# Halving the last tile's pair transfer and layers, and holding back early one-hots, in a DLRM kernel

## Chip, cores and metric

The kernel runs on one core of a Trainium2 chip. The metric is the device time of one execution in microseconds, lower is better.

## What is computed

The reference is a recommendation model's top: 26 embedding lookups, all pairwise dot products with the dense vector, and three dense layers. Cut to what matters:

```python
e = stack([tbl_f[ids[:, f]] for f in range(26)], axis=1)      # 512 x 26 x 128
combined = concatenate([dense[:, None, :], e], axis=1)         # 512 x 27 x 128
inter = einsum('bnd,bmd->bnm', combined, combined)             # 27 x 27 per sample
z = concatenate([dense, inter[:, triu_i, triu_j]], axis=1)     # 128 + 351
h = concatenate([z, dense], axis=1)                            # 607
h = maximum(h @ W_top1 + b_top1, 0)                            # 512
h = maximum(h @ W_top2 + b_top2, 0)                            # 256
y = h @ W_top3                                                 # 512 x 1
```

Tables have 1000, 1250, 12500 or 125000 rows, all values are float32.

## The kernel before

The 512 samples are four tiles (t) of 128. A tile is four groups of 32 samples (Q = 4, G = 32).

**Hot fields.** The twelve tables of 1000 rows are read whole and looked up by matmul. A table is 8 chunks (c) of 128 rows, split into a high part (ScalarE, `high_part`) and a low part (VectorE, `low_part`, L397 to L407). For each chunk a one-hot matrix of the samples' ids is built and TensorE multiplies both parts with it (`hot`, high at L640, low at L642). Fields go in pairs (p); a step is one chunk of one pair, four matmuls. Pairs 0 to 3 take all 512 samples at once (one-hots of 128x1024 for the two fields), pairs 4 and 5 take the first 256 samples (h = 0), later the second 256 (h = 1). VectorE makes the one-hots of chunks 0 to 6 (`one_hots_made`, L388 to L395), with the low parts between them in one queue, at the chunks that `LOW_BEHIND` lists: for pair 4 after chunks 1 and 2, for pair 5 after chunks 2, 3, 4 and 5. ScalarE makes the rest. A one-hot waits only until its place in the buffer has been used. In the second half's rounds (`step_made`, L418 to L424) VectorE also waits until TensorE has used the step `LEAD` = 4 steps before. After its first four second-half steps VectorE adds two parts of a weight (L430).

**Cold fields.** POOL gathers the rows of the other fourteen tables by indirect DMA (L360), TensorE transposes them (`turn`, L623), four fields at a time.

**The order after the first-half rounds** is written out by hand in the list `work` (L201 to L210), which TensorE, VectorE and ScalarE each walk. Its units are "pick" (a second-half step), "turn", "gram" (pair products of 8 samples of each of the four groups: 32 small matmuls of 27 by 27 columns, L662; GANGS = 4 per tile), "dense", "one" (layer one, four outputs of 128, each a dense matmul at L673 and three over the pairs at L692), "two" (layer two, two outputs, four matmuls each at L703) and "three" (layer three, L711 for tiles 0 to 2, where the weights are the activations and the moving operand has one column; L713 for tile 3, the other way round).

**Pairs.** ScalarE and VectorE copy the products to SBUF (L593, L460), SP and ACT write them to a scratch in HBM (`write`, L276, two DMAs each), wait for all four writes, and read them back with the pairs on the partitions (`repack`, L289, DMAs at L303, four per tile). Layer one of the tile waits for the four repacks. For tile 3 SP issues two of these and ACT two.

**Activations.** VectorE adds the bias and clamps (`layer_kept`, L432 to L447), each layer's outputs alternate between two PSUM banks; layer one of tile 3 has four banks of its own, so that its dense matmuls run ahead of its pairs.

Of the kernel before, what the change touches and what calls it, by code (L numbers as in the profile page):

```python
# [36 lines left out]
def dlrm_tower(nc, ids, hot_ids, dense, hot_tables, tables, w1_in, w2_in, vec_in, scratch, out):  # L37
# [11 lines left out]
    NQ = N * Q  # L49
    R = FULL + SHORT  # L50
    assert D == P and T == 4 and N == 27 and H1 == B and O2 == 2
    assert S % 2 == 0 and all(-(-tables[f].shape[0] // P) == C for f in HOT)
# [58 lines left out]
    with ExitStack() as ctx:  # L111
# [74 lines left out]
        moved_dve = sem("moved_dve")  # L186
        written = [sem(f"written{t}") for t in range(T)]
        repacked = [sem(f"repacked{t}") for t in range(T)]
        w1_ready = sem("w1_ready")
# [8 lines left out]
        def rest(t):  # L198
            return [("two", t, 0), ("two", t, 1), ("three", t, 0)]

        work = []  # L201
        for k in range(0, 2 * GANGS, 2):
# [11 lines left out]
        in_turn = [u for u in layers if u[:2] != ("one", T - 1)]  # L214
        follows = {u: in_turn[n - 2] for n, u in enumerate(in_turn) if n >= 2}

        def layer_bank(kind, t, o):
            if (kind, t) == ("one", T - 1):
                return turned[o][:].rearrange("d k b -> d (k b)")[:, 0:P] if o < 2 else gram[o - 2][:, 0:P]
            return acc[in_turn.index((kind, t, o)) % 2][:, 0:P]  # L220

# [43 lines left out]
        def gram_place(g):  # L265

            t, k = divmod(g, GANGS)
            return gram_s[:, t % 2, :, SPAN * k:SPAN * k + SPAN]

# [5 lines left out]

        def write(queue, t, samples):  # L276

            queue.wait_ge(moved_act, GANGS // 2 * (t + 1))
            queue.wait_ge(moved_dve, GANGS // 2 * (t + 1))
            for s in samples:  # L280
                queue.dma_start(scratch[t, s], gram_s[G * s:G * s + G, t % 2, :, :].rearrange("p m g -> p (m g)")
                                ).then_inc(written[t], 16)

        def every(t, apart, first, count, units):

            flat = scratch[t].rearrange("s n x -> s (n x)")[:, first * G:(first + apart * count) * G]
            return flat.rearrange("s (n x) -> n s x", n=count)[:, :, 0:units * G]

        def repack(queue, t, parts):  # L289

            queue.wait_ge(written[t], 16 * Q)
            if t >= 2:

                queue.wait_ge(acc_ready, acc_number["one", t - 2, O1 - 1] + 1)
            for part in parts:
                if part == 0:
                    to = pairs[0:FULL, t % 2, :, :]
                    src = every(t, APART, 1, FULL, 3)
                else:
                    c = part - 1  # L300
                    to = pairs[FULL:R, t % 2, :, c * G:c * G + G]
                    src = every(t, N + 1, diagonal_at(FULL, c, N), SHORT, 1)
                queue.dma_start(to, src).then_inc(repacked[t], 16)  # L303

# [3 lines left out]
        def _(sp):  # L308
# [31 lines left out]
            sp.wait_ge(acc_kept, acc_number["three", T - 2, 0] + 1)  # L340
            sp.dma_start(out[0:P * (T - 1), :].rearrange("(p t) o -> p (t o)", t=T - 1), y[:]).then_inc(out_written, 16)
# [24 lines left out]
        def _(dve):  # L366
# [64 lines left out]

            def layer_kept(kind, t, o):  # L432
                n = acc_number[kind, t, o]
                dve.wait_ge(acc_ready, n + 1)
                if n == 0:

                    dve.wait_ge(rest_landed, 32)
                if kind == "three":
                    if t < T - 1:
                        last = nc.vector.tensor_copy(y[:, t:t + 1], layer_bank(kind, t, o)[:, 0:1])  # L440
                    else:
                        last = nc.vector.tensor_copy(y_last[:], layer_bank(kind, t, o)[0:1, :])
                else:
                    to, bias = (h1, o) if kind == "one" else (h2, O1 + o)
                    last = nc.vector.tensor_scalar(to[:, t % 2, o, :], layer_bank(kind, t, o), vec[:, bias:bias + 1], 0.0,  # L445
                                                   ALU.add, ALU.max)
                last.then_inc(acc_kept, 1)  # L447
# [6 lines left out]
            def pairs_moved(t, k):  # L454
                g = GANGS * t + k
                dve.wait_ge(gram_ready, g + 1)
                if k == 1 and t >= 2:

                    dve.wait_ge(written[t - 2], 16 * Q)
                nc.vector.tensor_copy(gram_place(g), gram_bank(g)).then_inc(moved_dve, 1)  # L460

            for kind, t, i in work:
                if kind == "pick":
# [6 lines left out]
                elif kind in ("one", "two", "three"):  # L470
                    layer_kept(kind, t, i)

        @block.scalar
        def _(act):
# [112 lines left out]
            def pairs_moved(t, k):  # L587
                g = GANGS * t + k
                act.wait_ge(gram_ready, g + 1)
                if k == 0 and t >= 2:  # L590

                    act.wait_ge(written[t - 2], 16 * Q)
                nc.scalar.activation(gram_place(g), gram_bank(g), ACT.Copy).then_inc(moved_act, 1)  # L593

            for kind, t, i in work:
# [12 lines left out]
        def _(pe):  # L608
# [56 lines left out]

            def dense_part(t, o):
                if (t, o) == (0, 0):

                    pe.wait_ge(w1_ready, 1)
                if t == T - 1 and o >= 2:  # L670

                    pe.wait_ge(moved_dve if o % 2 else moved_act, GANGS // 2 * t + 1)
                nc.tensor.matmul(layer_bank("one", t, o), w1[:, 0, o * P:o * P + P], dense_t[:, t * P:t * P + P],  # L673
                                 start=True, stop=False)

            def layer(kind, t, o):
                oc = slice(o * P, o * P + P)
                bank = layer_bank(kind, t, o)
                if (kind, t, o) in in_turn[:2]:

                    pe.wait_ge(hot_kept, kept_at[S - 1, 1])
                if (kind, t, o) in follows:

                    pe.wait_ge(acc_kept, acc_number[follows[kind, t, o]] + 1)
                if kind == "one":
                    if t < T - 1:
                        dense_part(t, o)
                    if o == 0:

                        pe.wait_ge(repacked[t], 16 * REPACKS)  # L690
                    for c in range(3):
                        last = nc.tensor.matmul(bank, w1[0:R, 2 + c, oc],  # L692
                                                pairs[:, t % 2, :, c * G:c * G + G],
                                                start=False, stop=(c == 2))
                elif kind == "two":
# [3 lines left out]
                    for c in range(O1):  # L699
                        if o == 0:  # L700

                            pe.wait_ge(acc_kept, acc_number["one", t, c] + 1)
                        last = nc.tensor.matmul(bank, w2[:, c, oc], h1[:, t % 2, c, :],  # L703
                                                start=(c == 0), stop=(c == O1 - 1))
                else:
                    for c in range(O2):

                        pe.wait_ge(acc_kept, acc_number["two", t, c] + 1)
                        ends = vec[:, O1 + O2 + c:O1 + O2 + c + 1]
# [15 lines left out]
            for s, c, h in picks:  # L725
# [3 lines left out]
                if s % 2 and (s // 2, c) in BEHIND:  # L729
                    turn(*divmod(BEHIND[s // 2, c], NG))  # L730
            for kind, t, i in work:
                if kind == "pick":
# [6 lines left out]
                elif kind == "dense":  # L739
                    dense_part(t, i)  # L740
                elif kind in ("one", "two", "three"):
                    layer(kind, t, i)

# [63 lines left out]
```

## Time and profile before

| what | us |
|---|---|
| median of 3 runs | 105.7 |
| lowest, highest | 104.79, 106.08 |
| the profiled execution | 104.8 |
| its span in the trace | 103.0 |
| TensorE busy (PE, of the span) | 97.4 |
| VectorE, ScalarE, GpSimd busy | 65.2, 43.5, 59.3 |

In the profile PE is TensorE's matmul side and PEld its weight loads; DVE is VectorE, ACT ScalarE, POOL GpSimd, SP SyncE. Matmuls overlap in the records: the duration of one is longer than the spacing from one to the next. Times of rows are counted from the start of the span.

### The profile page before, as it was taken

What the parts mean: (1) busy time and instruction counts of PE and PEld (TensorE: products, weight loads), DVE (VectorE), ACT (ScalarE), POOL (GpSimd) and SP (SyncE); (2) the same over time, 40 slices, a digit from 0 to 9 for tenths busy, and PEclk for the clock granted to TensorE, in tenths of its full rate; (3) what the DMA queues carried; (4) which work ended last, traced back from release to release, by engine and by line L of the source; (5) the groups of instructions that cost most, each with busy time, mean ns of one, the idle gap of its engine ahead of it and who ended that gap; (6) DMA issues with size and microseconds to landing.
All of it is one profiled execution on the core that took longest, in us unless ns stands there. A gap on an engine that the chain in (4) does not pass through costs nothing.

```text
span 103.0 us, 3583 instructions
## 1 busy us (share of the span) xinstructions
PE 97.4 (95%) x1560; PEld 87.9 (85%) x1560; DVE 65.2 (63%) x133; ACT 43.5 (42%) x73; POOL 59.3 (58%) x63
## 2 busy tenths in 40 slices
PE   4989999999999999899999999999999995999992
PEld 4956788888888889899999999999999894999990
DVE  4499999999999998994283311851244631232442
ACT  3699996999839629997121112001010010100000
POOL 3177877777777877887777777777777000000000
PEclk9999999999999999999999999999999999999999
DMA  2999999976827992221222743754226400143000
GB/s 63 318 314 321 407 392 377 329 252 146 336 86 212 441 373 74 61 51 25 57 51 57 229 109 73 200 117 105 57 61 221 94 7 0 32 153 70 1 0 0
DMA packets 8246, 16.15 MB, mean 157 GB/s; under 512 B 4388, under 2 KB 4391, under 8 KB 7975
## 3 DMA queue, kind: packets, MB, share of 16 engines
q1 hardware_dynamic: 5776, 11.30, 32.5%
q0 software_dynamic: 1792, 3.67, 13.8%
q10 hardware_dynamic: 662, 0.95, 2.5%
q8 instruction: 12, 0.20, 0.8%
q14 instruction: 4, 0.02, 0.1%
HBM read 14.15 MB, written 1.77 MB: 155 GB/s over the span
## 4 chain that ended last, share of the span: by engine, by line
PE 55%; POOL 27%; issue 9%; DMA 6%; DVE 1%; ACTq 1%
POOL rows L360 27%; PE gram L662 16%; PE acc L692 8%; PE acc L703 7%; PE acc L640 4%; PE acc L642 4%; PE turned L623 3%; DMA ids_i<-in_ids 3%; PE acc L673 3%; DMA rows<-in_tbl,ids_i 3%; PE turned L640 2%; PE turned L642 2%; PE turned L692 1%; PE gram L692 1%; PE acc L711 1%
## 5 line engine op out<-in xcount | busy, mean ns | idle before, releaser
L360 POOL DMA_INDIRECT rows<-in_tbl,ids_i x56 | 58.4, 1043 | 20.1 <-issue 16.8
L394 DVE TENSOR_SCALAR one_hot<-ids_bc,row_of 128x512 fp32r<-128x512 int16 (+1 forms) x55 | 32.9, 628 | 2.2 <-PE turned L642 1.6
L640 PE MATMUL turned<-one_hot,table_hi 128*128 128x512 f32 (+1 forms) x64 | 21.1, 349 | 0.4 <-DVE one_hot L394 0.4
L640 PE MATMUL acc<-one_hot,table_hi 128*128 128x512 f32 (+1 forms) x64 | 20.9, 345 | 0.0
L642 PE MATMUL turned<-one_hot,table_lo 128*128 128x512 f32 (+1 forms) x64 | 20.4, 337 | 0.0
L642 PE MATMUL acc<-one_hot,table_lo 128*128 128x512 f32 (+1 forms) x64 | 20.3, 337 | 0.0
L662 PE MATMUL gram<-vecs_t 128*27 128x27 f32 x1024 | 17.3, 227 | 1.3 <-issue 1.2
L662 PEld LDWEIGHTS gram<-vecs_t 128*27 128x27 f32 x1024 | 16.0, 150 | 2.6 <-issue 1.5
L406 DVE TENSOR_TENSOR table_lo<-table,table_hi 128x512 fp32r<-128x512 f32 (+1 forms) x28 | 16.6, 601 | 0.4 <-ACT table_hi L530 0.4
L593 ACT ACTIVATE gram_s<-gram 128x216 f32<-128x216 f32 x8 | 2.8, 354 | 30.3 <-PE gram L662 30.3
L640 PEld LDWEIGHTS turned<-one_hot,table_hi 128*128 128x128 f32 x64 | 12.1, 189 | 2.8 <-DVE one_hot L394 1.0
L460 DVE COPY gram_s<-gram 128x216 f32<-128x216 f32 x8 | 3.1, 383 | 17.6 <-PE gram L662 17.6
L445 DVE TENSOR_SCALAR h<-acc,vec 128x128 f32<-128x128 f32 x20 | 7.0, 351 | 10.9 <-PE acc L692 5.9
L640 PEld LDWEIGHTS acc<-one_hot,table_hi 128*128 128x128 f32 x64 | 12.1, 189 | 1.3
L642 PEld LDWEIGHTS acc<-one_hot,table_lo 128*128 128x128 f32 x64 | 12.1, 190 | 1.2
L642 PEld LDWEIGHTS turned<-one_hot,table_lo 128*128 128x128 f32 x64 | 12.1, 189 | 1.2
L692 PE MATMUL acc<-pairs,w 117*128 117x128 f32 x72 | 10.0, 275 | 0.0
L692 PEld LDWEIGHTS acc<-pairs,w 117*128 117x128 f32 x72 | 9.0, 191 | 0.0
L496 ACT ACTIVATE h<-ids_bc,row_of 128x1024 f32<-128x1024 int16 (+1 forms) x9 | 8.6, 959 | 0.1
L530 ACT ACTIVATE table_hi<-table 128x1024 fp32r<-128x1024 f32 x8 | 8.1, 1052 | 1.0 <-DMA table<-in_hot 1.0
L703 PE MATMUL acc<-h,w 128*128 128x128 f32 x64 | 8.1, 277 | 0.0
L506 ACT ACTIVATE one_hot<-h 128x1024 fp32r<-128x1024 f32 (+1 forms) x9 | 7.8, 866 | 0.1
(53 smaller groups left out, 81.6 us busy)
## 6 DMA issues: line engine op xcount, KB each, us to landing
table<-in_hot SPq DMA_DIRECT2D x10, 512.0 KB, 5.9
w<-in_W_top SPq DMA_DIRECT2D x1, 1280.0 KB, 7.1
table<-in_hot SPq DMA_DIRECT2D x4, 256.0 KB, 3.5
ids_bc<-in_hot_ids SPq DMA_DIRECT2D x1, 1024.0 KB, 9.2
rows<-in_tbl,ids_i POOLq DMA_INDIRECT x56, 4.1
scratch<-gram_s SPq DMA_DIRECT2D x8, 108.0 KB, 2.1
scratch<-gram_s ACTq DMA_DIRECT2D x8, 108.0 KB, 2.3
pairs<-scratch SPq DMA_DIRECT2D x4, 156.0 KB
```

Of the source, the lines that this page charges most:

```text
L360: pool.indirect_dma_start(rows[:, t % RINGS, COLD.index(f), :], None, tables[f], bass.IndirectOffsetOnAxis(ap=ids_i[:, t, f:f + 1].bitcast ...
L394: nc.vector.tensor_scalar(two_of_hots(2 * p, c, h), ids_bc[:, 2 * p:2 * p + 2, hot_samples(h)], row_of[:, c:c + 1], None, ALU.is_equal).th ...
L406: nc.vector.tensor_tensor(table_lo[:, s % SPLITS, cs, :], table[:, s % TABLES, cs, :], table_hi[:, s % SPLITS, cs, :], ALU.subtract).then_ ...
L445: last = nc.vector.tensor_scalar(to[:, t % 2, o, :], layer_bank(kind, t, o), vec[:, bias:bias + 1], 0.0, ALU.add, ALU.max)
L496: nc.scalar.activation(square[:, :, hot_columns(s, h)], ids_bc[:, s:s + 2, hot_samples(h)], ACT.Square, scale=-1.0, bias=row_of[:, c:c + 1 ...
L506: nc.scalar.activation(two_of_hots(s, c, h), square[:, :, hot_columns(s, h)], ACT.Relu, scale=-1.0, bias=1.0).then_inc(hot_act, 1)
L530: nc.scalar.activation(table_hi[:, s % SPLITS, :, :], table[:, s % TABLES, :, :], ACT.Copy).then_inc(hi_ready, 1)
L640: nc.tensor.matmul(hot_bank(s, h), table_hi[:, s % SPLITS, c, :], picked, start=(c == 0), stop=False)
L642: nc.tensor.matmul(hot_bank(s, h), table_lo[:, s % SPLITS, c, :], picked, start=False, stop=(c == C - 1)).then_inc(hot_used, 1)
L662: last = nc.tensor.matmul(gram[k][G * s:G * s + N, i * N:i * N + N], one, one, start=True, stop=True)
L692: last = nc.tensor.matmul(bank, w1[0:R, 2 + c, oc], pairs[:, t % 2, :, c * G:c * G + G], start=False, stop=(c == 2))
L703: last = nc.tensor.matmul(bank, w2[:, c, oc], h1[:, t % 2, c, :], start=(c == 0), stop=(c == O1 - 1))
```

## The change

1. Tile 3 is treated in two halves of its gangs: after gangs 0 and 1, and after 2 and 3, a half is written to scratch and repacked by itself. A half has 16 samples of each group, 64 in all. The dense matmuls, layer one and layer two of tile 3 are issued for each half on 64 columns; layer three is issued once, for all 128. Semaphores for writes and repacks are split likewise. ScalarE's queue issues its repacks of both halves after both of its writes.
2. In `work` the four gangs of tile 3 no longer follow each other: layer three of tile 1 and the first output of layer one of tile 2 stand between the second and the third. The layers of the first half stand between those of tile 2.
3. The one-hots of the first-half rounds of pairs 4 and 5 also wait until TensorE has used the step four before.
4. The host puts the last tile's outputs in the other order.

```diff
-        work += [("gram", 3, k) for k in range(GANGS)] + [("three", 1, 0)] + one(2)
-        work += [("dense", T - 1, o) for o in range(O1)] + rest(2)[:2] + one(3)[:1] + rest(2)[2:] + one(3)[1:] + rest(3)
+        work += [("gram", 3, 0), ("gram", 3, 1)] + [("three", 1, 0), ("one", 2, 0)] + [("gram", 3, 2), ("gram", 3, 3)] + one(2)[1:]
+        work += last_dense(0) + rest(2)[:2] + last_one(0) + rest(2)[2:] + last_two(0)
+        work += last_dense(1) + last_one(1) + last_two(1) + [("three", T - 1, 0)]
...
-        def write(queue, t, samples):
+        def write(queue, t, samples, half=None):
 
-            queue.wait_ge(moved_act, GANGS // 2 * (t + 1))
-            queue.wait_ge(moved_dve, GANGS // 2 * (t + 1))
+            gangs = GANGS * t + (GANGS if half is None else GANGS // 2 * (half + 1))
+            queue.wait_ge(moved_act, gangs // 2)
+            queue.wait_ge(moved_dve, gangs // 2)
...
             for t in range(T):
-                write(sp, t, (0, 1))
-                repack(sp, t, (0, 1) if t == T - 1 else range(REPACKS))
+                for half in halves_of[t]:
+                    write(sp, t, (0, 1), half)
+                    repack(sp, t, range(REPACKS) if half is None else (0, 1), half)
...
                     s, was = place_before(2 * p, h)
                     dve.wait_ge(hot_used, used_at[s + 1, c, was])
+                if h == 0:
+                    n = C * (p - WHOLE) + c - LEAD
+                    dve.wait_ge(hot_used, used_at[2 * (WHOLE + n // C) + 1, n % C, 0 if n >= 0 else None])
...
-                    if i == GANGS - 1:
+                    if t < T - 1 and i == GANGS - 1:
                         write(act, t, (2, 3))
-                        if t == T - 1:
-                            repack(act, t, (2, 3))
+                    if t == T - 1 and i % 2:
+                        write(act, t, (2, 3), i // 2)
+            for half in halves_of[T - 1]:
+                repack(act, T - 1, (2, 3), half)
...
+                samples = dense_t[:, t * P:t * P + P]
+                if half is not None:
+                    samples = samples.rearrange("d (s g) -> d s g", s=Q)[:, :, GH * half:GH * half + GH]
+                nc.tensor.matmul(layer_bank("one", t, o, half)[:, columns_of(half)], w1[:, 0, o * P:o * P + P], samples,
                                  start=True, stop=False)
...
-                        last = nc.tensor.matmul(bank, w1[0:R, 2 + c, oc],
-                                                pairs[:, t % 2, :, c * G:c * G + G],
+                        last = nc.tensor.matmul(bank[:, columns], w1[0:R, 2 + c, oc],
+                                                pairs_of(t, half)[:, :, c * wide:c * wide + wide],
                                                 start=False, stop=(c == 2))
...
-                        last = nc.tensor.matmul(bank, w2[:, c, oc], h1[:, t % 2, c, :],
+                        last = nc.tensor.matmul(bank[:, columns], w2[:, c, oc], h1[:, t % 2, c, columns],
                                                 start=(c == 0), stop=(c == O1 - 1))
```

Here `halves_of[t]` is `(None,)` for tiles 0 to 2 and `(0, 1)` for tile 3; `last_dense(h)`, `last_one(h)` and `last_two(h)` list the four, four and two units of a half; `columns_of(half)` is a slice of 64 columns, `GH` is 16.

## Rows read from the trace of the kernel before

**Rows 1.** The page: busy time by engine, and TensorE's granted clock in 40 slices.

```profile
PE 97.4 (95%) x1560; PEld 87.9 (85%) x1560; DVE 65.2 (63%) x133; ACT 43.5 (42%) x73; POOL 59.3 (58%) x63
PEclk9999999999999999999999999999999999999999
```

**Rows 2.** The waits: who waited, for whom, total us, times, longest.

```profile
PE gram L662 <- issue: 1.2, 1, 1.2
...
PE gram L623 <- DMA rows<-in_tbl,ids_i: 0.3, 1, 0.3
```

**Rows 3.** The chain that ended last, its end: start us, us, what.

```profile
93.59 1.79 PE acc L703 x16
95.37 0.67 PE turned L692 x6
...
100.36 0.36 DVE h L445
```

**Rows 4.** Timeline of TensorE's weight loads, 88.4 to 89.6: start us, us, what.

```profile
88.41 0.52 PEld L711 LDWEIGHTS acc<-vec,h 128*128 128x128 f32 x4
88.85 0.30 PEld L673 LDWEIGHTS acc<-dense_t,w 128*128 128x128 f32 x2
89.07 0.64 PEld L692 LDWEIGHTS acc<-pairs,w 117*128 117x128 f32 x5
```

**Rows 5.** Windows of the pair products (L662): us, PE busy, clock, DMA share, GB/s.

```profile
57.40:59.48 2.08, 2.08 (x128) 1.00 0.74 234
...
73.16:75.50 2.34, 2.34 (x128) 1.00 0.18 46
83.30:88.41 5.11, 3.90 (x256) 1.00 0.03 6
```

**Rows 6.** Timeline of VectorE, 26 to 64 us.

```profile
36.77 2.85 DVE L394 TENSOR_SCALAR one_hot<-ids_bc,row_of 128x512 fp32r<-128x512 int16 x7
40.00 0.69 DVE L406 TENSOR_TENSOR table_lo<-table,table_hi 128x512 fp32r<-128x512 f32 x1 [0.37 <-ACT table_hi L530]
40.61 0.48 DVE L394 TENSOR_SCALAR one_hot<-ids_bc,row_of 128x512 fp32r<-128x512 int16 x1
...
47.65 1.51 DVE L394 TENSOR_SCALAR one_hot<-ids_bc,row_of 128x512 fp32r<-128x512 int16 x3 [1.33 <-PE turned L642]
```

**Rows 7.** Timeline of TensorE, 36.5 to 56 us.

```profile
37.04 0.39 PE L642 MATMUL acc<-one_hot,table_lo 128*128 128x512 f32 x1
...
39.13 0.28 PE L640 MATMUL turned<-one_hot,table_hi 128*128 128x256 f32 x1
...
41.36 0.28 PE L642 MATMUL turned<-one_hot,table_lo 128*128 128x256 f32 x1
...
43.28 0.28 PE L642 MATMUL acc<-one_hot,table_lo 128*128 128x256 f32 x1
...
45.19 0.28 PE L642 MATMUL acc<-one_hot,table_lo 128*128 128x256 f32 x1
...
47.33 0.28 PE L642 MATMUL turned<-one_hot,table_lo 128*128 128x256 f32 x1
```

**Rows 8.** Timeline of POOL, 26 to 50 us.

```profile
33.53 1.02 POOL L360 DMA_INDIRECT rows<-in_tbl,ids_i  x1 [0.31 <-issue]
...
36.31 1.45 POOL L360 DMA_INDIRECT rows<-in_tbl,ids_i  x1 [0.30 <-issue]
```

**Rows 9.** Timeline of ScalarE's queue, 88 to 95 us.

```profile
91.86 1.33 ACTq L303 DMA_DIRECT2D pairs<-scratch  x2
```

**Rows 10.** Windows of the whole core: us, busy by engine (x count), clock, DMA share, GB/s.

```profile
93.30:94.30 1.00, 1.00 (x11) 1.00 (x10) 0.00 (x0) 0.00 (x0) 0.00 (x0) 1.00 0.56 136
94.30:95.30 1.00, 1.00 (x11) 1.00 (x10) 0.35 (x1) 0.00 (x0) 0.00 (x0) 1.00 0.01 1
```

**Rows 11.** Groups by line and form: busy us, mean ns, idle before.

```profile
L445 DVE TENSOR_SCALAR h<-acc,vec 128x128 f32<-128x128 f32 x20 | 7.0, 351 | 10.9 <-PE acc L692 5.9 <-PE acc L703 5.0
...
L440 DVE COPY y<-acc 128x1 f32<-128x1 f32 x3 | 0.5, 154 | 0.2 <-PE acc L711 0.2
```

More of the change, by code:

```diff
@@ L50, in dlrm_tower @@
     R = FULL + SHORT
+    GH = G // 2
+    halves_of = {t: (None,) if t < T - 1 else (0, 1) for t in range(T)}
     assert D == P and T == 4 and N == 27 and H1 == B and O2 == 2
@@ L186, in dlrm_tower @@
         moved_dve = sem("moved_dve")
-        written = [sem(f"written{t}") for t in range(T)]
-        repacked = [sem(f"repacked{t}") for t in range(T)]
+        written = {(t, half): sem(f"written{t}_{half or 0}") for t in range(T) for half in halves_of[t]}
+        repacked = {(t, half): sem(f"repacked{t}_{half or 0}") for t in range(T) for half in halves_of[t]}
         w1_ready = sem("w1_ready")
@@ L199, in rest, with last_dense, last_one, last_two @@
             return [("two", t, 0), ("two", t, 1), ("three", t, 0)]
+        def last_dense(h):
+            return [("dense", T - 1, o, h) for o in range(O1)]
+        def last_one(h):
+            return [("one", T - 1, o, h) for o in range(O1)]
+        def last_two(h):
+            return [("two", T - 1, o, h) for o in range(O2)]
         work = []
@@ L284, in every @@
[L284 to L291, printed above, removed]
+                src = gram_s[G * s:G * s + G, t % 2, :, :].rearrange("p m g -> p (m g)")
+                if half is None:
+                    to = scratch[t, s]
+                else:
+                    src = src[:, N * GH * half:N * GH * (half + 1)]
+                    to = scratch[t, s].rearrange("n x -> (n x)").rearrange("(h n x) -> h n x", h=2, n=G)[half]
@@ new lines, in write, with every, pairs_of @@
+                queue.dma_start(to, src).then_inc(written[t, half], 16)
+        def every(t, half, apart, first, count, units):
+            wide = G if half is None else GH
+            at = first * wide + (G * N * GH * half if half else 0)
+            flat = scratch[t].rearrange("s n x -> s (n x)")[:, at:at + apart * count * wide]
+            return flat.rearrange("s (n x) -> n s x", n=count)[:, :, 0:units * wide]
+        def pairs_of(t, half):
+            if half is None:
+                return pairs[:, t % 2, :, :]
+            both = pairs[:, t % 2, :, :].rearrange("r s x -> r (s x)")
+            return both[:, 3 * Q * GH * half:3 * Q * GH * (half + 1)].rearrange("r (s x) -> r s x", s=Q)
@@ L292, in repack, with columns_of @@
+        def columns_of(half):
+            return slice(0, P) if half is None else slice(Q * GH * half, Q * GH * (half + 1))
+        def repack(queue, t, parts, half=None):
+            queue.wait_ge(written[t, half], 16 * Q)
             if t >= 2:
-                queue.wait_ge(acc_ready, acc_number["one", t - 2, O1 - 1] + 1)
+                queue.wait_ge(acc_ready, acc_number["one", t - 2, O1 - 1, None] + 1)
+            wide = G if half is None else GH
             for part in parts:
                 if part == 0:
-                    to = pairs[0:FULL, t % 2, :, :]
-                    src = every(t, APART, 1, FULL, 3)
+                    to = pairs_of(t, half)[0:FULL]
+                    src = every(t, half, APART, 1, FULL, 3)
@@ L299, in repack @@
                 else:
                     c = part - 1
-                    to = pairs[FULL:R, t % 2, :, c * G:c * G + G]
-                    src = every(t, N + 1, diagonal_at(FULL, c, N), SHORT, 1)
-                queue.dma_start(to, src).then_inc(repacked[t], 16)
+                    to = pairs_of(t, half)[FULL:R, :, c * wide:c * wide + wide]
+                    src = every(t, half, N + 1, diagonal_at(FULL, c, N), SHORT, 1)
+                queue.dma_start(to, src).then_inc(repacked[t, half], 16)
@@ L430, in _, with layer_kept @@
             nc.vector.tensor_tensor(w1[:, 0, :], w1[:, 0, :], w1[:, 1, :], ALU.add).then_inc(w1_ready, 1)
-            def layer_kept(kind, t, o):
-                n = acc_number[kind, t, o]
+            def layer_kept(kind, t, o, half):
+                n = acc_number[kind, t, o, half]
+                columns = columns_of(half)
                 dve.wait_ge(acc_ready, n + 1)
@@ L444, in layer_kept @@
                     to, bias = (h1, o) if kind == "one" else (h2, O1 + o)
-                    last = nc.vector.tensor_scalar(to[:, t % 2, o, :], layer_bank(kind, t, o), vec[:, bias:bias + 1], 0.0,
-                                                   ALU.add, ALU.max)
+                    last = nc.vector.tensor_scalar(to[:, t % 2, o, columns], layer_bank(kind, t, o, half)[:, columns],
+                                                   vec[:, bias:bias + 1], 0.0, ALU.add, ALU.max)
                 last.then_inc(acc_kept, 1)
@@ L457, in pairs_moved @@
                 if k == 1 and t >= 2:
-                    dve.wait_ge(written[t - 2], 16 * Q)
+                    dve.wait_ge(written[t - 2, None], 16 * Q)
                 nc.vector.tensor_copy(gram_place(g), gram_bank(g)).then_inc(moved_dve, 1)
-            for kind, t, i in work:
+            for kind, t, i, half in work:
                 if kind == "pick":
@@ L470, in _ @@
                 elif kind in ("one", "two", "three"):
-                    layer_kept(kind, t, i)
+                    layer_kept(kind, t, i, half)
         @block.scalar
@@ L590, in pairs_moved @@
                 if k == 0 and t >= 2:
-                    act.wait_ge(written[t - 2], 16 * Q)
+                    act.wait_ge(written[t - 2, None], 16 * Q)
                 nc.scalar.activation(gram_place(g), gram_bank(g), ACT.Copy).then_inc(moved_act, 1)
-            for kind, t, i in work:
+            for kind, t, i, half in work:
                 if kind == "pick" and i == C - 1:
@@ L730, in _ @@
                     turn(*divmod(BEHIND[s // 2, c], NG))
-            for kind, t, i in work:
+            for kind, t, i, half in work:
                 if kind == "pick":
@@ L739, in _ @@
                 elif kind == "dense":
-                    dense_part(t, i)
+                    dense_part(t, i, half)
                 elif kind in ("one", "two", "three"):
-                    layer(kind, t, i)
+                    layer(kind, t, i, half)
 def kernel(**inputs):
```

43 lines of the change are left out of this document (26 added, 17 removed).

## Prediction

> **What bounds the kernel now.** I read the page first. TensorE is busy for 97.4 of 103.0 us, at the full granted clock in all forty slices, and no other engine passes 65 [rows 1]. Then the waits by engine: what TensorE waited for once its long stretches ran is two pieces, 1.2 us inside the pair products with no releaser named, and 0.3 for gathered rows [rows 2]. Last the chain of waits over its end: from the pair products of tile 3 on it is TensorE without a break, a chain of layer pieces in the order of the work list [rows 3]. So the kernel is bounded by TensorE's instruction stream. A change pays by shortening that stream or by closing one of the small gaps; whatever adds to it is paid in full.
>
> **Part A: the last tile in halves, on TensorE.** In program counts, tile 3 has 4 dense matmuls, 12 of layer one and 8 of layer two: 24. Each f32 matmul stands in the trace as two matmul instructions and two weight loads (the 12 of layer one: x12 on turned and x12 on gram), so 48 instructions of each kind. The change issues them twice, each on 64 moving columns: 96. Layer three is issued once, as before.
>
> What does one cost at 64 columns? No row has that form, but both sides of it are there. With 128 columns: six in 0.67 us and sixteen in 1.79 us [rows 3], 0.112 us each. With one moving column and the same 128x128 weights (layer three of tiles 0 to 2): four weight loads start at 88.41 and the next group's at 88.85, which is 0.110 us each, and the dense group's two then take 0.22 [rows 4]. The pace is thus 0.11 us at 1 and at 128 moving columns. The duration of one row says nothing on pace (they overlap). I take 0.112 at 64 as well: what sets it is something that both ends share, and that is the load of 128 weight columns. So A costs 48 x 0.112 = **+5.4 us**. The other bound is a price that scales with moving columns, 0.056, and a cost of 0; nothing in the rows is near it. Above, a little more (0.12, the pace of the 256-column hot matmuls: sixteen from 43.28 to 45.19 [rows 7]) would make 96 x 0.12 - 5.4 = +6.1.
>
> The Trainium skill has a rule on either side, both on the page TensorE: Matmul & The Clock Gate. "LDWEIGHTS (loading the stationary operand)" prices a weight load by its columns, over 1.2: 107 ns for 128, whatever moves, which makes A 96 x 0.107 - 5.4 = +4.9. It speaks against this change and the one-column rows of [rows 4] agree. "Back-to-back issue gap" prices an isolated matmul by moving columns, over 2.4; doubled for the two passes that an f32 instruction seems to make, 64 columns would be some 58 ns, and by that A costs almost nothing. That is the rival below.
>
> **Part B: the order of the pair products.** Now the four gangs of tile 3 run back to back from 83.30 to 88.41: 5.11 us of which TensorE is busy 3.90. A pair of gangs takes 2.08 in tile 1 and 2.34 in tile 2, where other work stands between pairs [rows 5]. The change puts layer three of tile 1 and a quarter of layer one of tile 2 between the pairs; that work is only moved. If each pair takes tile 2's 2.34, B gives 5.11 - 4.68 = 0.43; at tile 1's 2.08 it gives 0.95; if the gap stays, 0. I take tile 2, the nearest in place: **-0.4 us**.
>
> **Part C: one-hots held back.** The first-half rounds (p 4 and 5, hot fields 8 to 11) have VectorE make 14 one-hots of 128x512, with 6 low parts of the tables in the same queue. Seven one-hots run without pause in 36.77 to 39.62, 0.40 apart, up to round p 5, c 2, while TensorE is in round p 4 [rows 6, 7]. So the new wait binds. Its price is in what stands behind it: low parts, which TensorE needs.
>
> The release is the second field's low matmul, four steps earlier. The same hold in the second half shows the delay: VectorE starts at 47.65, TensorE's releasing matmul at 47.33, so 0.32 from start to start [rows 6, 7]. In round p 4 this hurts nobody: c 3 waits for the last matmul of p 3 (37.04 + 0.39), is made by about 38.05, and is used at 39.13 [rows 7]; low parts of fields 8 and 9 are done by 37.7 and needed at 39.97.
>
> In round p 5 it does. One-hot c 2 waits for step 6 of p 4, whose low matmul starts at 41.36 [rows 7]; it starts at 41.68 instead of 39.2. Then in queue order, with 0.40 per one-hot and 0.60 per low part (40.00 to 40.61) [rows 6]: low part of field 10 from 42.08, one-hot c 3 from 42.68, low part of field 11 from 43.08, there at 43.76. Before, it started at 41.00. TensorE wants it at 43.28 [rows 7]: +0.5. Next, c 4 waits for that same matmul, now at 43.76, so it starts at 44.08; then low part two of field 10 (44.48), c 5 (45.08), low part two of field 11 (45.48, there at 46.16). TensorE wants that at 45.19, with the 0.5 at 45.67 [rows 7]: +0.5 more. The rest of the queue (c 6, four one-hots of the second half, the sum of the weights) then runs from 46.16 to about 48.9; c 6 is needed at 46.9, the second half's first at 47.9, and the next held step after 51, so no third stall. C costs **+1.0 us**.
>
> A gain stands against it: a gather on POOL takes 1.45 us where VectorE writes one-hots back to back, 1.02 elsewhere [rows 8]; spread out, the rows may land 0.3 sooner and the 0.3 wait at 42.45 goes [rows 2]. In my sum that is swallowed, since the low part of field 11 comes at 43.76 either way. Bounds: -0.3 (only the gain) to +1.5 (each step of VectorE's queue 0.1 slower).
>
> **Part D: the transfers.** Writes of tile 3 go from 4 to 8, repacks from 4 to 8, on SP and ACT. Times here include C's 1.0. The first half's gangs end near 86.6, its write is issued 0.56 later (as 88.41 to 88.97), and the second's gangs end near 90.2. ACT's share of the first repack is queued behind its second write: 90.8 + 0.8, so 91.6, and lands in 2.5 (issued 91.86, DMA share 0.56 until 94.30 and 0.01 after [rows 9, 10]): 94.1. TensorE asks for it after the rest of layer one of tile 2 (2.7), four dense halves (0.9) and layer two of tile 2 (1.8): 95.6. SP's second write stands behind its first repack, until some 91; second repack issued by 94.5, landed by 97, wanted at 101.4. Both hidden: **0**. In the kernel before the margin is 0.8 (94.3 against 95.1), so the change relieves a wait that doesn't exist. If the first repack took 2 us more, 0.5 would show.
>
> **Part E: the end.** The second half's four activations of layer one have 0.67 us of TensorE between them, as now; layer two's first three chunks cover the fourth. The six more VectorE operations fall in its idle time. The last one on the path is 128x64 instead of 128x128: 351 ns against 154 for a copy of one column [rows 11], so half way, **-0.1** (0 to -0.2).
>
> **Sum.** +5.4 - 0.4 + 1.0 + 0 - 0.1 = +5.9 us. The profiled execution took 104.8 us (span 103.0 and 1.8 around it): 110.7, span 108.9. It lies 0.9 under the median of 105.7 and at the lowest of the three; from the median the sum gives 111.6. I put the forecast between, at **111.1**.
>
> **Rivals.**
> 1. The hold costs nothing, because VectorE catches up or rows land sooner, and the gap in the pair products goes wholly: 5.4 - 0.95 - 0.3 - 0.1 = +4.05, 109.7 from the median. For it: TensorE has 0.3 of wait there anyway. Against: the low part of field 11 comes at 43.76 even then. Chance 0.2.
> 2. The hold or the transfers cost more: VectorE's queue at +1.5, gap kept, 0.12 per matmul, which is 6.1 + 1.5 = +7.6, 113.3 from the median. For it: two low parts are late already and each is behind waits. Against: nothing else that VectorE does grows. Chance 0.1.
> 3. On the other side, not slower: TensorE's price follows the moving columns. The place is the 96 halved matmuls, the price 0.056, A is 0, and the rest is -0.4 + 1.0 - 0.1 = +0.5: 106.2 from the median. It decides from the pace: under 0.073 us for each halved matmul ((5.4 + 2.1 - 0.5) / 96) the kernel stays within 2%, under 0.051 it is faster. For it: no row has 64 columns, and the pair products, 27 columns on either side, pass at 0.016 each (128 in 2.08 [rows 5]), so issuing is not the limit. Against: one moving column cost 0.110 with 128 weight columns. Chance 0.05. The skill's issue-gap formula, cited above, would give this time.
> The forecast itself has 0.65.
>
> **Range and chances.** Main case: A 5.4 to 6.1, B 0 to -0.95, C 0.3 to 1.3, E -0.1, so +4.7 to +7.3, from either anchor 109.5 to 113.0, its upper ends unlikely together. It takes in most of rival 1; rival 3 and the tail of 2 are left out. I give 109.2 to 112.6. A measurement of this kernel can tell about 2%, 2.1 us. Faster by more 0.01, within 0.05, slower 0.94.
>
> **What would show it.** Layer one and two of tile 3, half by half, must show 24 layer-one instructions in about 2.7 us for each half; 1.4 would be rival 3. Between the pairs of gangs no gap over 0.3. On TensorE near 43.3 and 45.7 waits for table_lo, released by VectorE, 1.0 together; none means C is wrong. No TensorE wait for the repacks. The prediction is wrong as a whole if the stretch from the last pair products to the end grows by less than 3 us.

## The result and the profile after

The changed kernel takes 110.79 us (median of four runs, 109.83 to 110.98) against 105.47 for the kernel before in the same session: a ratio of 1.0488, 95% interval 1.0395 to 1.058. It is slower by some 5 us. (A median here is over all executions of a kernel; a ratio leaves out those over 1.5% above the fastest of the same kernel.) The span of the profiled execution went from 103.0 to 108.8.

The page of the changed kernel, busy time and TensorE's clock, beside [rows 1]:

```profile
PE 103.8 (95%) x1608; PEld 94.4 (87%) x1608; DVE 67.3 (62%) x139; ACT 43.5 (40%) x73; POOL 59.5 (55%) x63
PEclk9999999999999999999999999999999999999999
```

There are 48 more matmul instructions and 48 more weight loads, and TensorE is busy 6.4 us longer, at the same clock. It is as full as before; its stream got longer.

The waits of the changed kernel, beside [rows 2]:

```profile
PE acc L689 <- DVE table_lo L450: 1.0, 2, 0.6
...
PE gram L709 <- issue: 0.6, 1, 0.6
```

The wait for rows is gone, two waits for a low part have come, and the gap with no releaser is 0.6 instead of 1.2 and has moved: it now lies in tile 2's products (at 76.97). The first wait for a low part, in the timelines of TensorE and VectorE of the changed kernel:

```profile
43.20 0.67 DVE L450 TENSOR_TENSOR table_lo<-table,table_hi 128x512 fp32r<-128x512 f32 x1
43.93 0.39 PE L689 MATMUL acc<-one_hot,table_lo 128*128 128x256 f32 x1 [0.55 <-DVE table_lo L450]
44.43 0.52 DVE L438 TENSOR_SCALAR one_hot<-ids_bc,row_of 128x512 fp32r<-128x512 int16 x1 [0.55 <-PE acc L689]
```

The chain that ended last in the changed kernel, from tile 3's first pair products, beside [rows 3]:

```profile
85.08 1.97 PE gram L709 x109
87.04 0.54 PE acc L767 x4
...
88.58 1.91 PE gram L709 x106
90.49 0.42 PE acc L726 x2
...
96.04 1.29 PE turned L748 x12
97.33 1.34 PE gram L748 x12
98.67 0.39 PE acc L767 x4
99.06 1.84 PE acc L759 x16
100.90 0.45 PE turned L726 x4
101.35 0.45 PE gram L726 x4
101.79 1.34 PE turned L748 x12
103.13 1.34 PE gram L748 x12
104.47 1.80 PE acc L759 x16
106.27 0.02 issue
106.30 0.30 DVE h L490
```

Layer one of a half (L748) is 24 instructions in 2.6 to 2.7 us and layer two (L759) 16 in 1.8, what all 128 samples cost before: sixteen in 1.79, six in 0.67 [rows 3]. Each stands there twice.

The windows of the pair products of tile 3, beside [rows 5]:

```profile
85.08:86.97 1.89, 1.89 (x128) 1.83 (x128) 1.00 0.03 9
88.51:90.42 1.91, 1.91 (x128) 1.83 (x128) 1.00 0.40 111
```

3.80 us for the four gangs instead of 5.11, without a gap.

From these and the timelines of both kernels the 5.8 us of span can be laid out by place. Start of the second half's hot rounds: 48.38 against 46.89, +1.5. From there to tile 3's products: 36.7 against 36.4, +0.3 (the gap of 0.6 in tile 2 lies here). Those products: -1.3. TensorE's other work from their first pair to layer three of tile 3 (1.54 between the pairs, and 90.42 to 106.19): 17.31 against 11.84, +5.5. The end: 2.6 against 2.75, -0.1.

### The profile page after: what moved, and what is told of

Read it like the earlier page. It is cut to its first block, busy times and chain, and to the rows that moved or that the text cites. A ratio compares the mean times of both kernels' runs of the same rounds, so it can differ in the third digit from the quotient of the medians.

```text
span 108.8 us, 3712 instructions
## 1 busy us (share of the span) xinstructions
PE 103.8 (95%) x1608; PEld 94.4 (87%) x1608; DVE 67.3 (62%) x139; ACT 43.5 (40%) x73; POOL 59.5 (55%) x63
## 4 chain that ended last, share of the span: by engine, by line
PE 91%; DVE 4%; issue 2%; POOL 1%; DVEq 0%; POOLq 0%
PE gram L709 15%; PE turned L687 10%; PE acc L689 10%; PE turned L689 10%; PE acc L687 10%; PE acc L759 8%; PE acc L748 7%; PE turned L670 3%; PE acc L726 3%; PE gram L748 2%; PE turned L748 2%; PE gram L670 2%; DVE one_hot L438 2%; DVE table_lo L450 2%; PE gram L780 2%
## 5 line engine op out<-in xcount | busy, mean ns | idle before, releaser
L438 DVE TENSOR_SCALAR one_hot<-ids_bc,row_of 128x512 fp32r<-128x512 int16 (+1 forms) x55 | 33.8, 636 | 3.3 <-PE acc L689 1.6
L490 DVE TENSOR_SCALAR h<-acc,vec 128x128 f32<-128x128 f32 (+1 forms) x22 | 7.5, 340 | 12.2 <-PE acc L759 6.0
L759 PE MATMUL acc<-h,w 128*128 128x128 f32 (+1 forms) x80 | 10.1, 277 | 0.0
L748 PE MATMUL acc<-pairs,w 117*128 117x128 f32 x72 | 10.0, 275 | 0.0
L759 PEld LDWEIGHTS acc<-h,w 128*128 128x128 f32 x80 | 9.4, 192 | 0.0
L748 PEld LDWEIGHTS acc<-pairs,w 117*128 117x128 f32 x72 | 9.0, 191 | 0.0
```

What stands on the lines that cost most here:

```text
L490: last = nc.vector.tensor_scalar(to[:, t % 2, o, columns], layer_bank(kind, t, o, half)[:, columns], vec[:, bias:bias + 1], 0.0, ALU.add, ...
L748: last = nc.tensor.matmul(bank[:, columns], w1[0:R, 2 + c, oc], pairs_of(t, half)[:, :, c * wide:c * wide + wide], start=False, stop=(c == 2))
L759: last = nc.tensor.matmul(bank[:, columns], w2[:, c, oc], h1[:, t % 2, c, columns], start=(c == 0), stop=(c == O1 - 1))
```

## Experiments

Each ran on the same chip as runs of the kernel before; ratios are to those, with 95% intervals.

**1. The layers whole again.** Everything of the change stays, but tile 3's layers are issued once on 128 columns:

```diff
-        work += last_dense(0) + rest(2)[:2] + last_one(0) + rest(2)[2:] + last_two(0)
-        work += last_dense(1) + last_one(1) + last_two(1) + [("three", T - 1, 0)]
+        work += [("dense", T - 1, o) for o in range(O1)] + rest(2)[:2] + one(3)[:1] + rest(2)[2:] + one(3)[1:] + rest(3)
```

The waits and the order of the columns in the matmuls' operands follow from it and are cut here.

> The changed kernel with the dense part, layer one and layer two of tile 3 issued once on 128 columns in the order of the kernel before; transfers in halves, the split gangs and the hold stay. Theory: 48 matmul instructions fewer at 0.112 us, 5.4 us less than the changed kernel: 110.8 - 5.4 = 105.4, which with the hold's 1.0 and the gained gap is about the kernel before; the pairs have landed by 95.6 and are wanted at 95.9, so a wait for them is 0 to 0.5. Rival (the layers in halves are not what costs): more than 108.

105.78 us, ratio 1.0041 (0.9999 to 1.0083): 5.0 less than the changed kernel by the medians, 4.7 by the ratios, span 104.0 instead of 108.8. The end of it, by the chain that ended last:

```profile
96.15 0.91 PE turned L754 x6
97.06 0.34 PE acc L773 x4
97.40 0.78 PE turned L754 x6
98.18 1.34 PE gram L754 x12
99.52 1.84 PE acc L765 x16
```

Its waits show what was given back:

```profile
PE turned L754 <- DMA pairs<-scratch: 0.7, 1, 0.7
```

48 instructions at 0.112 are 5.4, less 0.7 for a wait on the repack that the long layers had hidden. The halved layers are the cost, nearly all of it. The transfers in halves are not: they are still in this kernel, as is the hold, which alone has ratio 1.010 (experiment 3a).

**2. What sets the price of a matmul.** Three kernels on the kernel before, tile 3's dense, layer-one and layer-two matmuls once, on fewer columns:

```diff
-                                                pairs[:, t % 2, :, c * G:c * G + G],
+                                                pairs[:, t % 2, :, c * G:c * G + wide // Q],
...
-                        last = nc.tensor.matmul(bank, w2[:, c, oc], h1[:, t % 2, c, :],
+                        last = nc.tensor.matmul(bank[0:tall, 0:wide], w2[:, c, oc], h1[:, t % 2, c, 0:wide],
```

with `oc` cut to `tall` weight columns; `wide, tall` is (64, 128), (128, 64) and (64, 64). The dense matmuls, the banks and VectorE's activations of tile 3 are cut likewise. These kernels leave out half, half and three quarters of that tile's layers; only their times are of use.

> The kernel before, with tile 3's dense, layer-one and layer-two matmuls issued once on 64 moving columns and 128 weight columns; half of that tile's samples are left out. Theory (the load of 128 weight columns sets the pace): spacing 0.11 us as with 128 moving, time unchanged at 105.5. Rival (the moving columns set it): spacing 0.056, 48 x 0.056 = 2.7 less, 102.8.

> The kernel before, with the same matmuls of tile 3 on 64 weight columns and 128 moving columns; half of the outputs of both layers are left out. If both sides bound the pace at 128 columns: spacing 0.11, time unchanged. If the weight load alone does: 0.056 and 2.7 less.

> The kernel before, with the same matmuls of tile 3 on 64 weight columns and 64 moving columns; three quarters of the work of these layers are left out. Theory: only with both sides halved does the pace halve: spacing 0.056 to 0.06 and some 2.7 less, unless VectorE's activations (0.28 each) or the repack end last then. Rival (a fixed price for each instruction of about 0.11): unchanged.

The twelve layer-one instructions on the banks called gram, in the chain of each kernel. 128 weight columns, 64 moving:

```profile
98.00 1.34 PE gram L695 x12
```

64 weight columns, 128 moving:

```profile
98.43 1.31 PE gram L695 x12
```

64 and 64:

```profile
99.46 0.70 PE gram L695 x12
```

So 0.112, 0.109 and 0.058 us for each, against 0.112 for 128 and 128 [rows 3]. In these four forms the pace is that of the slower side, at 128 by 128 both sides are equally slow, and halving one of them gives nothing; a fixed price for each instruction would have left the last at 0.11. The first kernel's time says the same: ratio 1.0035 (0.9973 to 1.0096), with half of the columns left out; the second took 105.92 in one run. This pace of the moving side holds for the f32 operands of the layers alone: the hot matmuls, whose one-hots and low parts VectorE writes as fp32r [rows 6], move 256 columns at 0.12 [rows 7].

The third had one run, 105.69 us, span 103.9, where the pace alone would make it some 2.6 faster (48 x 0.054). Tile 3's products already start 0.9 late, at 84.15 instead of 83.30, with waits for gathered rows (1.2 instead of 0.3). Windows of the whole core (the columns as in [rows 10]) show where the rest went:

```profile
86.00:88.00 2.00, 0.62 (x46) 0.50 (x40) 0.38 (x1) 0.00 (x0) 0.00 (x0) 1.00 0.00 0
88.00:90.00 2.00, 2.00 (x102) 1.95 (x103) 0.38 (x1) 0.35 (x1) 0.00 (x0) 1.00 0.04 8
90.00:92.00 2.00, 2.00 (x11) 2.00 (x11) 0.29 (x2) 0.00 (x0) 0.00 (x0) 0.51 0.60 166
92.00:94.00 2.00, 2.00 (x14) 2.00 (x13) 0.57 (x2) 0.00 (x0) 0.00 (x0) 0.63 0.23 74
94.00:96.00 2.00, 2.00 (x22) 1.81 (x21) 0.70 (x2) 0.00 (x0) 0.00 (x0) 1.00 0.36 80
```

The granted clock, the third number from the end, is 0.51 in the window from 90, the lower level of 1.2 GHz; the trace has that level from 90.06 to 93.47. It came two microseconds after a stall of 1.4 in the pair products, in which TensorE did nothing. Eleven instructions passed in 2 us instead of about eighteen. Half speed for 3.4 us costs some 1.7. With 0.2 more in the gap that is all that the shorter layers gained: from tile 3's products to the end it is 19.75 us, and 19.7 in the kernel before.

The fall doesn't belong to this kernel. The other kept traces have none ahead of their last 0.5 us, but the mean granted clock of each execution is on record, and 0.984 or less, a fall of that size or more, stands at 16 of the 76 executions of kernels in which the four gangs of tile 3 follow each other (11 of 55 of the kernel before, 3 of 10 with 64 moving columns, once with the hold alone, and here). Of the 54 executions of kernels with the gangs parted none has less than 0.997; on one chip it is 7 of 23 against none of 26. So the fall goes with the order of the gangs, and perhaps with the stall in them (experiments 4 and 5); that the stall causes it isn't shown, as most executions with one kept their clock.

**3a. The hold alone, and the change without it.**

```diff
+                if h == 0:
+                    n = C * (p - WHOLE) + c - LEAD
+                    dve.wait_ge(hot_used, used_at[2 * (WHOLE + n // C) + 1, n % C, 0 if n >= 0 else None])
```

added to the kernel before, and taken out of the changed one.

> The kernel before with the wait in the first-half one-hots and nothing else. Theory: two waits of TensorE for table_lo, 1.1 together, and the second half starts 1.5 later: 105.5 + 1.5 = 107.0. Rival (earlier rows pay it back): 105.5, with the wait for rows before pair 5 gone.

> The changed kernel without the wait in the first-half one-hots. Theory: the second half's first hot matmul started at 48.38 us against 46.89 before, so the hold costs 1.5; without it that start is at 46.9 again, no wait of TensorE for table_lo, and the time is 110.8 - 1.5 = 109.3 (ratio to before about 1.035). Rival: the time is lost elsewhere and the hold is free: 110.8.

The hold alone: 106.16 us, ratio 1.010 (1.0043 to 1.0157). Waits of TensorE in that kernel:

```profile
PE acc L645 <- DVE table_lo L409: 1.2, 3, 0.5
```

Its second half starts at 48.49 instead of 46.89, but tile 3's products at 84.54 instead of 83.30, and the span grows by 1.3. Without the hold the changed kernel took 109.9 us, ratio 1.0455 (1.0392 to 1.0518), an interval that overlaps the changed kernel's: 0.9 less by the medians, 0.3 by the ratios. Its span is 107.5, 1.3 less. It has the start back (46.80), and then the waits show a floor behind it:

```profile
PE turned L667 <- DMA rows<-in_tbl,ids_i: 1.2, 1, 1.2
```

This is the last group's transpose, at 82.45. POOL's last gather is issued at 79.17 there, 78.95 before, 79.23 in the changed kernel: POOL doesn't follow TensorE's delay. A delay of TensorE before that point is partly absorbed by it, and so is a gain. The kernel before already ran close to this floor: there the same transpose starts at 82.07, 3.1 after the gather's issue; without the hold it is 3.3. Both expectations had 1.5. What reaches the end is 1.1 by the ratio of the hold alone (0.5 to 1.7 by its interval) and 1.3 of span in both pairs, of which the second holds the changed kernel's gap of 0.6 in tile 2, missing without the hold.

**3b. The hold, with the low parts ahead of it.**

```diff
-    LOW_BEHIND.update({WHOLE - 1: (0, 1, 3, 4, 5, 6), WHOLE: (1, 2), WHOLE + 1: (2, 3, 4, 5)})
+    LOW_BEHIND.update({WHOLE - 1: (0, 1, 3, 4, 5, 6), WHOLE: (1, 2, 6, 6), WHOLE + 1: (2, 3)})
```

> The changed kernel with the low parts of fields 10 and 11 moved ahead in VectorE's queue: the first two right after pair 4's last one-hot, the other two after chunks 2 and 3 of pair 5; the hold stays. Theory (the hold costs only by the low parts queued behind it): no wait of TensorE for table_lo, the second half starts at 46.6 to 46.9 instead of 48.4; as in the kernel without the hold some of it is lost to rows near 82, so 110.8 - 1.0 = 109.8. Rival (the one-hots themselves come too late): waits for one_hot in place of table_lo, 110.8.

109.89 us, ratio 1.0423 (1.0355 to 1.0491), span 107.6: the same as taking the hold out. The waits:

```profile
PE turned L687 <- DVE one_hot L438: 0.3, 1, 0.3
PE acc L687 <- DVE one_hot L438: 0.3, 1, 0.3
PE acc L689 <- DVE table_lo L450: 0.2, 1, 0.2
```

The low parts' waits fell from 1.0 to 0.2, with the hold in place, so it costs mainly by what is queued behind it. Not wholly: the 0.3 on acc, at 45.34, is for a held one-hot, as the rival had it in part (the 0.3 on turned is at the kernel's beginning). The start of the second half, 47.49, is later than the expected 46.9 since already pair 4 began 0.5 later in this execution (38.07 against 37.55); from there it took 9.4 us, against 10.8 in the changed kernel and 9.2 without the hold.

**4. The gap in the pair products.** The changed kernel with its four gangs together, and the kernel before with them parted (by layer three of tile 1 and one output of layer one of tile 2, or by layer three alone):

```diff
-        work += [("gram", 3, k) for k in range(GANGS)] + [("three", 1, 0)] + one(2)
+        work += [("gram", 3, 0), ("gram", 3, 1)] + [("three", 1, 0), ("one", 2, 0)] + [("gram", 3, 2), ("gram", 3, 3)] + one(2)[1:]
```

This is the edit of the second; the first has it backwards, and the third moves `("three", 1, 0)` alone.

> The changed kernel with the four gangs of tile 3 back to back again. Theory: the gap returns, the four gangs take 5.1 and the time is 110.8 + 1.3 = 112.1. Rival: the gap doesn't depend on the order; four gangs take 3.8 and the time is 110.8.

> The kernel before with layer three of tile 1 and the first output of layer one of tile 2 between the second and third gang of tile 3, and the last tile whole. Theory: the gap of 1.2 inside the pair products belongs to four gangs back to back, so the two pairs take 1.9 each, as in the changed kernel, and 1.3 is gained; but the repacked pairs of tile 3 landed only 0.8 before their use, so half of that comes back as a wait for the repack: 105.5 - 0.8 = 104.7. Rival: the gap has nothing to do with the order and stays, 105.5.

> The kernel before with only layer three of tile 1 (0.45 us) between the second and third gang of tile 3. Theory: even so little work removes the gap, 1.2 gained in the pair products, and since less work is moved ahead of the last gang, the wait for the repack is shorter than with the larger filler: 105.5 - 0.9 = 104.6. Rival: the gap needs more filler and stays, 105.5.

Together again: 111.5 us, ratio 1.0628 (1.0583 to 1.0674), where 112.1 was expected. That is 1.3% more than the change by the ratios, 0.7 us by the medians, and only 0.2 in span, as the changed kernel's profile has its gap of 0.6 in tile 2. The gap is back:

```profile
PE gram L709 <- issue: 1.0, 1, 1.0
```

It stood in all of the kernels with four gangs together (0.96 to 1.38) and was at most 0.42 in tile 3 in those with them parted. So the order makes it. But parting alone gains nothing that the ratios show: 105.1 us, ratio 1.0019 (0.9975 to 1.0063), and 104.77, ratio 0.9997 (0.9939 to 1.0056). Both expectations, gains of 0.8 and 0.9, failed. The waits of the first of these:

```profile
PE turned L692 <- DMA pairs<-scratch: 0.9, 1, 0.9
PE gram L662 <- issue: 0.7, 2, 0.4
```

0.9 came back as a wait for the repack, more than the half expected, and smaller gaps turned up in the products of tiles 1 and 2, which the kernel before doesn't show in its profile though its code is the same until there.

**5. Where the gap sits.** The kernel before with twenty more warm-up matmuls at its start, each two matmul instructions and two weight loads:

```diff
-    WARM = (3, 4)
+    WARM = (3, 24)
```

> The kernel before with 20 more warm-up matmuls ahead of the first table, 40 matmul instructions and 40 weight loads. Theory: the gap in the pair products of tile 3 sits at a fixed distance in TensorE's instruction stream (a multiple of the 16 KB packets of the instruction queue), so it comes 80 instructions earlier in the code: after matmul 119 of the four gangs instead of 159. Rival (it belongs to the data or to a place in the kernel): after 159 as before. The time is some 2 to 4.5 us longer by the added matmuls.

The timeline of TensorE in the kernel before, without the shift, tile 3 (x is the count of matmul instructions before and after the gap):

```profile
83.30 2.40 PE L662 MATMUL gram<-vecs_t 128*27 128x27 f32 x159
...
86.91 1.57 PE L662 MATMUL gram<-vecs_t 128*27 128x27 f32 x97 [1.20 <-issue]
```

And shifted, tile 1 and tile 3:

```profile
64.54 2.15 PE L662 MATMUL gram<-vecs_t 128*27 128x27 f32 x126
67.84 0.29 PE L662 MATMUL gram<-vecs_t 128*27 128x27 f32 x2 [1.15 <-issue]
...
87.10 3.64 PE L662 MATMUL gram<-vecs_t 128*27 128x27 f32 x247
91.98 0.35 PE L662 MATMUL gram<-vecs_t 128*27 128x27 f32 x9 [1.24 <-issue]
```

Neither was right as written: the gap comes after matmul 247, not after 119 or 159. But 159 - 40 + 128 = 247, and 128 matmuls with their weight loads are 256 instructions. In tile 1 the same. There the run with layer three between the pairs has its gap after matmul 38 (128 - 90):

```profile
62.27 1.67 PE L662 MATMUL gram<-vecs_t 128*27 128x27 f32 x90 [0.21 <-issue]
```

The shifted one has it after 126, which is 38 - 40 + 128. Both gaps moved by -40 in a grid of 128. The page lists 12 packets and 0.20 MB on the queue of kind instruction, so about 16 KB each. The gaps stand at the ends of blocks of 256 instructions of TensorE's stream. This holds for every gap: with the weight loads, the matmuls and TensorE's recorded semaphore instructions numbered through, all 18 gaps of 0.2 us or more in the pair products of the fourteen traces stand 193 or 194 instructions past a multiple of 256.

The traces also hold the single packets of that queue, and these say what is late. In the kernel before TensorE passed a block end at 83.71; a packet of 16384 bytes ran from 84.19 to 85.40; TensorE went on past the next block end at 86.91, 1.51 after the packet. All 18 gaps end 1.30 to 1.56 us after the end of the packet that belongs to them, and at none of the 158 block ends that have one (packets and ends taken in their order) did TensorE go on sooner than 1.28 after it. So what TensorE waits for is the next block, fetched only around the time that it passes the end before. From that end to the next 0.5, 1.2 and 1.5 make 3.2 us; the block between them, pair products alone, lasted 2.0, and the gap is the other 1.2.

That also says what four gangs in a row do: they fill a whole block. All eight blocks with 126 or more matmuls of pair products ended in a gap of 0.96 to 1.38; one of them is in tile 1 of the shifted kernel, where only two gangs follow each other. Two blocks with 124 and 125 had 0.20 and 0.42, and those with 118 or fewer, the rest being longer instructions, had none or up to 0.84, depending on when their packet came. The Trainium skill fits the blocks: Runtime: NRT & Kernel Launch, section "Instruction fetch mechanics", has engines refilled in 16 KiB blocks of 256 instructions, the crossing mostly hidden. Here, where a gang pair passes 256 instructions in 1.9 us, it was not: 0.2 to 1.4 us. No run changed the fetch itself; that it is late rests on where the gaps stand and on the times of the packets. The time, 109.28 in one run, has the added matmuls in it.

**6. The parts that looked good, together.** The kernel before with the hold, the low parts ahead as in 3b and layer three between the pairs.

> The kernel before with the hold, the low parts ahead as in the run low_ahead, and layer three of tile 1 between the second and third gang of tile 3; last tile whole. If the hold lets POOL's rows land earlier, the waits for rows near 42 (0.3) go, the gap in tile 3's pairs goes (1.2), and 0.2 comes back as a wait for the repack: 105.3 - 1.3 = 104.0. Rival: stalls without a releaser turn up elsewhere in the pair products, as in the run split_three: 105.3.

104.61 us, ratio 0.9998 (0.9948 to 1.0047): the same as before. Its span is 102.7, 0.3 less. Waits for a one-hot (0.3), for the repack (0.3), and a gap of 0.4 stand where a gap of 1.2 and a wait of 0.3 stood. The rival was right on the time; what is left of the gap is in tile 3, though, not elsewhere.

## Why the prediction came out

The time was forecast at 111.1 within 109.2 to 112.6 and is 110.79. The direction and the largest term are right; two terms were mis-sized and cancel in part. Of the signs it named, these came: 24 layer-one instructions in 2.6 to 2.7 us for each half, no gap between the pairs of gangs, 1.0 of waits for low parts, and no wait for a repack.

- **Part A** (+5.4): +5.5 in the trace, 5.0 by experiment 1 with 0.7 of wait in it. That a price found at 1 and at 128 moving columns holds at 64 is shown by experiment 2, and so is its reason, with an addition: "the load of 128 weight columns" is one of two equal limits. Rival 3 had both pace and time wrong. The Trainium skill's rule in TensorE: Matmul & The Clock Gate, section "LDWEIGHTS (loading the stationary operand)", would have given +4.9, near what was measured.
- **Part B** (-0.4, bounds 0 and -0.95): **mis-sized**; the products shrank by 1.3, beyond the bound. The step that took tile 2's pair (2.34) as the nearest row failed: tile 1's and tile 2's pairs were themselves not at TensorE's pace of 1.9. The order does decide, as experiment 4 shows, and by what experiment 5 shows: no block is left that pair products fill. But not every gap is gone: one of 0.6 stands in tile 2 in the same profile.
- **Part C** (+1.0): the mechanism is as told, low parts stuck behind held one-hots, and TensorE waits where it was to wait. The term at its place is **mis-sized**: the second half starts 1.5 later. The low part of field 11 started at 43.20, not 43.08. A release to VectorE took 0.50 from a matmul that had itself just waited (43.93 to 44.43), not the 0.32 of [rows 6] and [rows 7], and a low part took 0.73 to 0.74 from its start to its use, not 0.68. The two listed waits, 1.0, count only the time in which the engine stood; from start to start the second low matmul came at 46.59 instead of 45.19. What reaches the end is 1.0 to 1.3 (experiment 3a), by luck near the forecast, as the rows near 82 absorb the rest, a floor that the prediction didn't see when it took TensorE's stream as the only bound. The rows near 42 did land sooner and their wait went, and that was swallowed, as written.
- **Part D** (0): right for the changed kernel, no wait for a repack. That the relief is for a wait that doesn't exist holds only as long as the gap and the long layers cover it: with the gangs parted and the layers whole, 0.2 to 0.9 of it appeared (0.9 and 0.2 in experiment 4, 0.7 in 1, 0.3 in 6).
- **Part E** (-0.1): -0.1; the last activation is 0.28 instead of 0.35.
- **The +0.3** between the second half's start and tile 3's products was in no part; tile 2's gap of 0.6 lies in that stretch.

The sum of +5.9 met 5.8 in span since B's missing 0.9 outweighs C's 0.5 and the 0.3: luck. By the medians the change cost 5.3; that 111.1 lies so near is also owed to the anchor between a profiled execution at the lowest of three and their median.

## What to carry to other kernels

Before splitting a TensorE stage to start it sooner, price the matmul by both of its sides: here, with 128 weight columns, 64 moving columns cost as much as 128, so two halves cost double. Look for the price at the small end in rows that the kernel already has, such as a last layer with one moving column. Before adding a wait to a queue, list what stands behind the waiting instruction and who needs it; here moving that ahead took the cost away. In long runs of very small matmuls look at where blocks of 256 instructions end, and put longer instructions into a block that would otherwise hold small ones alone; moving the stream by some instructions moves the gap. And after removing a stall look at what was hidden by it: here a repack, a gather, and then another stall.

## What the runs showed of the hardware

- f32 matmul instructions pass at 0.112 us for 128 weight by 128 moving columns, 0.112 for 128 by 64, 0.109 for 64 by 128, 0.058 for 64 by 64.
- Stretches of small matmuls at 256 instructions in 1.9 us show gaps of 0.2 to 1.4 us with no releaser, all at the ends of blocks of 256 instructions of TensorE's stream; which ends have one can differ between profiles of the same code.
- TensorE went past a block end never sooner than 1.28 us after the end of the 16 KB packet of the instruction queue that belongs to it, and all 18 gaps ended 1.30 to 1.56 us after it.
- After a stall of 1.4 us inside such a stretch one execution had TensorE at the lower clock for 3.4 us, two microseconds later. A mean clock that low stands at 16 of 76 executions with the four gangs together, at none of 54 with them parted.
